# Passage from attention to feed-forward: row scalars two steps earlier, w1 split in two halves, maxima ahead of the first eviction

### What does this kernel compute?

```python
def _layer(x, wqkv, qs, ksc, wo, lg, lb, w1, b1, w2, b2):    # x: 16 sequences of 512 rows, 128 columns; twice
    b, n, _ = x.shape
    h = shift_token(x)                                       # the second 64 columns come from the row before
    q, k, v = jnp.split(h @ wqkv, 3, axis=-1)                # 8 heads of 64
    q, k, v = (to_heads(q), to_heads(k), to_heads(v))
    q = l2norm(q) * qs
    k = l2norm(k) * ksc
    q, k = rotary_xpos(q, k)
    o = local_attention(q, k, v)                             # windows of 64 rows, softmax over 128
    o = o.transpose(0, 2, 1, 3).reshape(b, n, INNER)
    x = x + o @ wo
    h = shift_token(x)
    mu = h.mean(-1, keepdims=True)
    var = h.var(-1, keepdims=True)
    h = (h - mu) / jnp.sqrt(var + 1e-05) * lg + lb
    h = h @ w1 + b1                                          # 128 -> 2 * 341
    a, g = jnp.split(h, 2, axis=-1)
    h = a * jax.nn.gelu(g, approximate=False)
    x = x + h @ w2 + b2
    return x
```

### Which lines change?

- The rows folded ahead of feed-forward are those of 13 sequences, not 14; the other three are folded in feed-forward's steps. `FOLD` is 59, not 61. The first fold and its square lie a step ahead of `FOLD`, and the exchange between neighbours three steps behind it, not two, so that each product with the shift matrix comes a whole step behind what it reads.
- `w1` is split in two halves of 341 columns, in steps 57 and 59 on GpSimd (the high parts in steps 56 and 58 on ScalarE), and no longer in step 66.
- VectorE takes the maxima of tile 63 ahead of the first eviction of `hnT`. That eviction lies in two halves around the first reciprocal, and the `hi` and `lo` parts of `hnT` behind the last reciprocal. TensorE transposes the second sequence's rows behind the first transposes of probabilities and not ahead of them.
- In feed-forward's steps 3 to 7, VectorE does the small operations for the last rows' scalars ahead of the `lo` part of the next `hnT` or of the gate products, and not behind them.

```diff
@@ -312,7 +312,7 @@
                        for a in range(2))
 
 
-        n0 = (SEQS - 2) * TILES
+        n0 = (SEQS - 3) * TILES
         f_root = rz0[:, 0:5 * n0].rearrange("p (n k) -> p n k", k=5)
         f_stepv = rz0[:, 5 * n0:7 * n0].rearrange("p (n k) -> p n k", k=2)
         h_diff = rz1[:, 0:2 * NT]
@@ -374,10 +374,11 @@
         H_STEPS = 5
 
 
-        PARTS = ((0, SEQS - 2), (SEQS - 2, SEQS))
+        PARTS = ((0, SEQS - 3), (SEQS - 3, SEQS))
         MOVE_AT = ((2, 3 * P), (7, 0))
         W1_BANKS = ((3, 4), (5, 6), (0, 2))
-        FOLD = NT - 3
+        FOLD = NT - 5
+        W1_AT = NT - 7, NT - 5
 
         def w1_bank(c, n, h):
 
@@ -537,6 +538,12 @@
                     between()
                 if not t.layer:
                     late_rows(t.n)
+                if t.n in W1_AT:
+                    k = W1_AT.index(t.n)
+                    cols = slice(k * HID, (k + 1) * HID)
+                    pool.wait_ge(w1_hi, 2 * t.layer + k + 1)
+                    nc.gpsimd.tensor_tensor(w1_hl[:, 1, cols].bitcast(F32R), w1_s[:, cols], w1_hl[:, 0, cols],
+                                            ALU.subtract).then_inc(w1_lo, 1)
                 normalise_p(t.back(2), 1)
 
             def late_rows(n):
@@ -690,8 +697,6 @@
                 step(Tile(l, SEQS - 1, TILES - 1), between=lambda: ffn(0, 0))
                 step(Tile(l, SEQS - 1, TILES))
                 ffn(1, 1)
-                pool.wait_ge(w1_hi, l + 1)
-                nc.gpsimd.tensor_tensor(w1_hl[:, 1, :].bitcast(F32R), w1_s[:, :], w1_hl[:, 0, :], ALU.subtract).then_inc(w1_lo, 1)
                 step(Tile(l, SEQS - 1, TILES + 1))
                 seq_steps(pool, 2, 3, ffn, lambda k: step(Tile(l + 1, 0, k)) if l + 1 < DEPTH else None)
 
@@ -756,7 +761,14 @@
             def norms(t):
 
 
-                if t.at(FOLD):
+                if t.n + 1 in W1_AT:
+                    k = W1_AT.index(t.n + 1)
+                    cols = slice(k * HID, (k + 1) * HID)
+                    act.wait_ge(ffn_w_in, 16 * N_FFN_W * (t.layer + 1))
+                    nc.scalar.activation(w1_hl[:, 0, cols].bitcast(F32R), w1_s[:, cols], ACT.Copy).then_inc(w1_hi, 1)
+
+
+                if t.at(FOLD - 1):
                     act.wait_ge(f_diff, t.layer + 1)
                     nc.scalar.activation(h_mom[:, 3, 0:n0, :].rearrange("p n a -> p (n a)"), h_diff[:, 0:2 * n0], ACT.Square,
                                          scale=(DIM / 8.0) ** 0.5).then_inc(f_sq, 1)
@@ -979,8 +991,6 @@
                         step(Tile(l + 1, 0, k))
 
                 evict(Tile(l, SEQS - 1, TILES + 1))
-                act.wait_ge(ffn_w_in, 16 * N_FFN_W * (l + 1))
-                nc.scalar.activation(w1_hl[:, 0, :].bitcast(F32R), w1_s[:, :], ACT.Copy).then_inc(w1_hi, 1)
                 exponents(Tile(l, SEQS - 1, TILES + 1))
                 evict(Tile(l, SEQS - 1, TILES + 2))
                 exponents(Tile(l, SEQS - 1, TILES + 2))
@@ -1325,7 +1335,7 @@
                 nc.vector.bn_stats(h_stats[:, w.n, 0, :], xf[:, w.n, 0:64])
                 nc.vector.bn_stats(h_stats[:, w.n, 1, :], xf[:, w.n, 64:P]).then_inc(h_st, 1)
 
-            def step(t, front=True, rest=True):
+            def step(t, front=True, rest=True, behind_maxima=None):
                 b, e, h, o, w = t.back(1), t.back(2), t.back(3), t.back(4), t.back(5)
 
                 def invert(t, a):
@@ -1414,9 +1424,11 @@
                     dve.wait_ge(wo_done, o.done())
                     if t.at(FOLD):
                         join(t.layer)
-                    if t.at(FOLD + 2):
+                    if t.at(FOLD + 3):
                         neighbours(t.layer, 0)
                     nc.vector.tensor_tensor(xf[:, o.n, :], xf[:, o.n, :], ps[:, 2, 2 * P:3 * P], ALU.add).then_inc(x_attn, 1)
+                if behind_maxima:
+                    behind_maxima()
                 invert(e, 0)
                 if not t.layer:
                     late_rest(t)
@@ -1448,14 +1460,18 @@
                         last_join(l)
                     if n == 8:
                         neighbours(l, 1)
-                    if on(n, 1) and n != 2:
+                    if 4 <= n < 8:
+                        last_roots(l, n - 4)
+                    if on(n, 1) and n > 3:
                         split_hn(g)
                     if on(n, 2):
                         r = g - 2
                         for c in range(CH):
                             if n == 2 and c == 1:
                                 add_last(l)
-                            if n == 2 and c == 2:
+                            if n == 3 and c == 1:
+                                last_moments(l)
+                            if n == 2 and c == 2 or n == 3 and c == 1:
                                 split_hn(g)
                             dve.wait_ge(gelu_done, CH * r + c + 1)
                             late = n == SEQS + 1 and l + 1 < DEPTH
@@ -1481,10 +1497,6 @@
                         end_moments(s - 3, True)
                     if l + 1 == DEPTH and n == SEQS + 3:
                         end_rows()
-                    if n == 3:
-                        last_moments(l)
-                    if 4 <= (n or 0) < 8:
-                        last_roots(l, n - 4)
                     if n == FFN_HEAD - 2 and l + 1 < DEPTH:
                         nc.vector.memset(u_late[CH - 1][96:P, :], 1.0).then_inc(late_ones, 1)
                         rotation(l + 1)
@@ -1512,18 +1524,22 @@
                     rows = slice(NT - 2, NT)
                     nc.vector.tensor_tensor(x1[:, rows, :], x1[:, rows, :], xf[:, rows, :], ALU.add).then_inc(late_sum, 1)
 
-                def evict_hn(s):
+                def evict_hn(s, half):
 
                     g = l * SEQS + s
-                    if s:
-                        dve.wait_ge(hnT_lo, g)
-                    for part, dst, src in ((slice(64, P), slice(0, 1), norm0[64:P, s:s + 1]),
-                                           (slice(0, 64), slice(0, SEQ), ps[0:64, 1, :]),
-                                           (slice(64, P), slice(1, SEQ + 1), ps[64:P, 1, :])):
-                        if dst.stop == SEQ:
-                            dve.wait_ge(hnT_done, g + 1)
-                        last = nc.vector.tensor_scalar(hnT[part, dst], src, lgb_s[part, 0:1], lgb_s[part, 1:2], ALU.mult, ALU.add)
-                    last.then_inc(hnT_in, 1)
+                    if not half:
+                        dve.wait_ge(ffn_w_in, 16 * N_FFN_W * (l + 1))
+                        dve.wait_ge(norm_ready, 2 * l + 1)
+                        if s:
+                            dve.wait_ge(hnT_lo, g)
+                        nc.vector.tensor_scalar(hnT[64:P, 0:1], norm0[64:P, s:s + 1], lgb_s[64:P, 0:1], lgb_s[64:P, 1:2],
+                                                ALU.mult, ALU.add)
+                        dve.wait_ge(hnT_done, g + 1)
+                    part = slice(64 * half, 64 * half + 64)
+                    last = nc.vector.tensor_scalar(hnT[part, half:half + SEQ], ps[part, 1, :], lgb_s[part, 0:1], lgb_s[part, 1:2],
+                                                   ALU.mult, ALU.add)
+                    if half:
+                        last.then_inc(hnT_in, 1)
 
                 def split_hn(g):
 
@@ -1538,16 +1554,14 @@
                     nc.vector.tensor_tensor(xf[:, n, :], xf[:, n, :], ps[:, 2, 2 * P:3 * P], ALU.add).then_inc(x_attn, 1)
 
                 late = [Tile(l, SEQS - 1, TILES + k) for k in (1, 2, 3, 4)]
-                step(late[0], rest=False)
-                dve.wait_ge(ffn_w_in, 16 * N_FFN_W * (l + 1))
-                dve.wait_ge(norm_ready, 2 * l + 1)
-                evict_hn(0)
+                step(late[0], behind_maxima=lambda: evict_hn(0, 0))
+                evict_hn(0, 1)
+                step(late[1], rest=False)
                 dve.wait_ge(hnT_in, l * SEQS + 1)
                 nc.vector.tensor_copy(hnT_hl[:, 0, :].bitcast(F32R), hnT[:, 0:SEQ]).then_inc(hnT_hi, 1)
                 split_hn(l * SEQS + 1)
-                step(late[0], front=False)
-                step(late[1], rest=False)
-                evict_hn(1)
+                evict_hn(1, 0)
+                evict_hn(1, 1)
                 step(late[1], front=False)
                 statistics(late[2].back(5))
                 ffn(2, 2)
@@ -1671,7 +1685,7 @@
                    start=True, stop=True).then_inc(norm_moved, 1)
 
 
-            def step(t, front=True, rest=True, behind_values=None, between=None):
+            def step(t, front=True, rest=True, behind_values=None, behind_first=None, between=None):
                 d, b, h, o = t.back(2), t.back(1), t.back(3), t.back(4)
                 if t.at(4) and not t.layer:
                     pe.wait_ge(on_ready, SEQS)
@@ -1782,6 +1796,8 @@
                         pe.wait_ge(v_in, b.back(1).done())
                     project(2).then_inc(v_done, 1)
                 transpose_p(0)
+                if behind_first:
+                    behind_first()
```

(4 more changed lines are left out.)

### Where does the old version spend its time?

How to read it: one execution, slowest core, us unless ns; L and a number is a source line. 1 busy time by engine, 2 the same in 40 slices (tenths; PEclk the granted TensorE clock), 3 DMA queues, 4 the chain that set the end, 5 groups by cost and what they waited for, 6 DMA issues and landing times.

```text
span 1412.4 us, 42287 instructions
## 1 busy us (share of the span) xinstructions
PE 1358.6 (96%) x15023; PEld 1092.6 (77%) x15023; DVE 1094.9 (78%) x3163; ACT 1175.8 (83%) x3843; POOL 1032.4 (73%) x969
## 2 busy tenths in 40 slices
PE   7999999999999999989998999999999999989997
PEld 6987777777777777777886777777777777777786
DVE  5868889898998888865547888888888888875566
ACT  4768998988999999965556999999999999985685
POOL 5867887888888888772324887888788888782575
PEclk9999999999999999999999999999999999999999
DMA  4101211111111111101001211111111111100112
GB/s 157 54 9 41 55 38 42 36 35 42 36 36 40 38 36 46 33 13 40 0 1 27 56 38 39 40 39 42 37 43 35 42 36 43 36 20 1 31 31 60
DMA packets 73903, 53.91 MB, mean 38 GB/s; under 512 B 40060, under 2 KB 58464, under 8 KB 73696
## 3 DMA queue, kind: packets, MB, share of 16 engines
q1 hardware_dynamic: 72016, 49.70, 14.5%
q10 hardware_dynamic: 1680, 1.52, 0.3%
HBM read 9.26 MB, written 4.19 MB: 10 GB/s over the span
## 4 chain that ended last, share of the span: by engine, by line
PE 70%; ACT 15%; DVE 7%; issue 5%; DMA 2%; POOL 1%; SPq 0%; DVEq 0%; ACTq 0%; POOLq 0%
PE ps L1695 12%; PE ps L1851 9%; ACT prob L729 9%; PE ps L1732 8%; PE ps L1707 8%; PE ps L1756 7%; PE ps L1776 6%; PE ps L1818 5%; PE ps L1871 4%; PE ps L1721 3%; ACT sq L747 2%; PE ps L1796 2%; DMA x<-in_x_dram 2%; DVE x L1127 1%; ACT kT L783 1%
## 5 line engine op out<-in xcount | busy, mean ns | idle before, releaser
L729 ACT ACTIVATE prob<-ps,smax 128x128 f32<-128x128 f32 x1024 | 365.8, 393 | 13.6 <-DVE smax L1346 13.6
L1352 DVE TENSOR_TENSOR sT<-ps,tab 128x512 f32<-128x512 f32 x512 | 325.9, 678 | 39.7 <-ACT sq L747 39.4
L579 POOL TENSOR_TENSOR prob<-prob,rsum 128x512 f32<-128x512 f32 x256 | 266.1, 1040 | 118.1 <-DVE rsum L1338 118.1
L564 POOL TENSOR_TENSOR qk_sum<-sT 128x1024 f32<-128x1024 f32 x128 | 303.4, 2370 | 47.9 <-DVE sT L1352 32.0
L1695 PE MATMUL ps<-wqkv_hl,hT 128*128 128x512 f32 x1152 | 329.5, 412 | 0.0
L572 POOL TENSOR_TENSOR qk_sum<-qk_sum,rn 128x512 f32<-128x512 f32 x256 | 261.8, 1044 | 41.5 <-DVE rn L1409 36.4
L729 ACT ACTIVATION_READ_ACCUMULATOR prob<-ps,smax 128x1 f32 x1024 | 240.3, 235 | 0.0
L1695 PEld LDWEIGHTS ps<-wqkv_hl,hT 128*128 128x128 f32 x1152 | 197.8, 189 | 28.4 <-issue 0.2
L738 ACT ACTIVATE pT<-ps 128x512 f32<-128x512 f32 x256 | 161.9, 633 | 62.1 <-PE ps L1707 61.3
L1346 DVE TENSOR_REDUCE smax<-ps 128x4 f32<-128x512 f32 x256 | 174.5, 682 | 50.4 <-PE ps L1732 50.2
L1707 PE MATMUL ps<-id_f,prob 128*128 128x128 f32 x1024 | 163.8, 283 | 9.9 <-POOL prob L579 6.4
(11 more groups left out here) (217 smaller groups left out, 2482.2 us busy)
## 6 DMA issues: line engine op xcount, KB each, us to landing
vb<-va SPq DMA_DIRECT2D x224, 128.0 KB, 2.3
x<-in_x_dram SPq DMA_DIRECT2D x16, 256.0 KB, 2.8
xpair<-xf SPq DMA_DIRECT2D x64, 64.0 KB
xpair<-xf SPq DMA_DIRECT2D x64, 63.5 KB
out_dram<-x SPq DMA_DIRECT2D x15, 256.0 KB, 2.3
wqkv_s<-in_wqkv_dram SPq DMA_DIRECT2D x1, 768.0 KB, 4.7
wqkv_s<-in_wqkv_dram ACTq DMA_DIRECT2D x1, 768.0 KB, 4.3
w_s<-in_w_dram SPq DMA_DIRECT2D x2, 341.0 KB
```

What stands on the lines that cost most here:

```text
L564: nc.gpsimd.tensor_tensor(qk_sum[:, :, :], qk_c[:, :, :], qk_s[:, :, :], ALU.add).then_inc(summed, 1)
L579: nc.gpsimd.tensor_tensor(part, part, rsum[:, a * PAIRS:(a + 1) * PAIRS].unsqueeze(2).to_broadcast([P, PAIRS, P]), ALU.mult).then_inc(pn_r ...
L729: last = nc.scalar.activation(prob[:, j, :], ps[:, 3 + a, i * P:(i + 1) * P], ACT.Exp, bias=smax[:, j:j + 1], accum_out=psum_p[:, j:j + 1])
L1352: return nc.vector.tensor_tensor(dst[:, w, :].rearrange("p a (h d) -> p a h d", d=DH)[:, :, :, to:to + n], ps[:, w, :].rearrange("p a (h d ...
```

### How fast was the old version?

| what | value |
|---|---|
| median of 3 runs | 1415.96 us (1414.85 to 1418.33) |
| the profiled execution | 1414.24 us, span 1412.4 us |
| busy share of the span | PE 96%, ACT 83%, DVE 78%, POOL 73% |
| 612 to 621 us (9.00 us) | PE busy 8.24, ACT 6.74, DVE 7.27, POOL 8.84, granted clock 1.00 |
| 621 to 630 us (9.00 us) | PE busy 6.21, ACT 6.51, DVE 3.85, POOL 4.82, granted clock 0.81 |
| 630 to 640 us (10.00 us) | PE busy 10.00, granted clock 1.00 |
| VectorE from 615.82 us | eviction of the first `hnT` 0.28 and 1.64 us, its `hi` copy 0.97, its `lo` subtraction 1.41 |
| GpSimd from 619.62 us | subtraction for the low part of `w1`, whole width, 2.08 us |
| ScalarE from 616.72 us | copy for the high part of `w1`, whole width, 0.77 us |
| `prob` by the reciprocal sums on GpSimd (L579) | 1040 ns one; idle before 118.1 us in all, all of it for the sums |

### What did the forecast say?

TensorE, busy for 96% of the span, was taken to set the pace. Savings of 2 x (1.1 + 0.8 + 0.6 - 0.2) + 0.6 = 5.2 us gave 1410.7 us, between 1405.5 and 1414.8.

### Did it help?

Faster: a run takes 0.95% less time than it did.

The changed kernel took 1402.13 us (median; 1402.08 to 1402.51) against 1415.4 us before (1414.36 to 1418.33): 13.3 us less, a ratio of 0.9905 with a 95% interval of 0.9892 to 0.9917. That is faster, as forecast, but two and a half times the 5.2 us that the sum gave, and outside the range. The profiled execution has a span of 1400.1 us, against 1412.4.

A forecast was written before the change was run, and what follows sets the result against it.

The forecast's parts named there:

- the seam: Attention's end: maxima taken first start 1.6 us earlier, TensorE's waits of 2.05 and 0.74 us shrink; 0.8 us a layer.
- the early weight split: Steps 57 and 59: lands in GpSimd's idle time, but ScalarE gains two copies in a tight stretch; costs 0.2 us a layer.
- step 3: Feed-forward: TensorE's 1.81 us wait for a gate product shrinks with the low part behind the first; 0.6 us a layer.
- 0.6 us for the clock: First feed-forward product: 2.91 us in one layer, 1.65 in the other; a shorter gap may end that, half the time.
- Two waits before the shift products: Before the products that move row scalars: waits of 0.54 and 0.62 us both go; 1.1 us a layer.
- The risk named as the strongest: First rows' low part 2 us later than counted, split delays attention another microsecond; 1418 us; slower with 0.07.

### Why was the prediction wrong: one place not read, the clock behind waits left almost out, one wait that was no path?

**Main cause.** The kernel became 13.3 us faster (1415.4 to 1402.13) because VectorE's new order shortened or removed TensorE's waits at three places of each layer, and because TensorE's clock then fell less often behind these places. The places are the seam, where attention's last steps meet the first feed-forward product, and feed-forward's steps 3 and 8. With all three orders put back, and only the earlier fold and the early weight split kept, the kernel took 1416.29 us against 1414.9 before. With only the old fold put back it kept the whole gain, at 1401.83 us. One by one, step 3's order put back alone cost 5.9 us, the seam's 4.3 and that of the last scalars, for which step 8 waits, 2.3.

**The step that failed.** The prediction said that in the passages TensorE idles only where its rows name a wait, and took the sum of those waits for the gain, with 0.6 us for the clock. So it put step 8 at nothing. Between the two profiled executions, step 8 became 2.3 us shorter in the first layer and 4.0 in the second, 6.3 of the 12.3 us between the spans. The stretches that the sum did count became 5.3 us shorter, where it had 5.2. That agreement is in part luck: the fold gave 0.2 us a layer and not 1.1, step 3 gave 1.3 and not 0.6, and these two errors largely cancel. It also holds for these two executions only: with the seam's or step 3's order put back, the profiles show slow products there in both layers.

**Half of it is waits, half is clock.** The waits that the timeline names for TensorE, from 575 to 700 us and from 1220 to 1345 us, add up to 17.0 us in the profile before and 11.2 us after: 5.8 us. The mean granted clock of the two profiled executions is 0.993 and 0.997; the missing 0.007 of 1412.4 us and 0.003 of 1400.1 us are 9.9 and 4.2 us, so about 5.7 us (an estimate: the clock is given to three places). Together that is 11.5 of the 12.3 us between the spans. In the rows it shows as products of one shape at two speeds: 12 of `w1`'s products took 3.0 us where the clock was 1.00, and 4.3 and 5.5 us behind the waits in step 8, in stretches of 0.79 and 0.62. With the step-3 order put back, one stretch of 4 us from 642 to 646 us has a granted clock of 0.50. The Trainium skill ("TensorE: Matmul & The Clock Gate", Part 1) gives the clock gate's two states as 1.2 and 2.4 GHz. The trace agrees as far as it can be read: 0.50 and 1.00 are these two levels, and values between them can be read as means over stretches that hold both.

**Two waits before the shift products, counted with 1.1 us a layer: worth 0.2.** These products move the row scalars by one row. The prediction took every wait of TensorE for path. Both waits went, but with the old fold in the otherwise changed kernel the time was 1401.83 us, no slower, and the stretch from tile 50's output product to tile 61's, in which both stand, took 88.2 us a layer against 88.0. TensorE came earlier to places where it then waited for GpSimd and ScalarE: four waits of 0.20, 0.32, 0.41 and 0.34 us, 1.27 us in all, stood in the first layer where the kernel with the old fold has none. The two waits that went were 0.54 and 0.62 us. The 0.2 us a layer that the prediction charged for the early weight split do not show: with the old fold and the early split, that stretch took 88.2 us in each layer, and 88.4 and 88.2 us in the kernel before.

**The seam, counted with 0.8 us a layer: mechanism right, price too low.** The maxima started earlier and the waits fell from 2.05 and 0.74 us to 1.58 and 0.20, 1.0 us a layer. (By the prediction's own figures, 625.69 less about 625.0, the term would have been 0.7.) But the old order alone cost 4.3 us. Over the profiled executions of the kernels before and after and of six variants between them, the first product behind the long waits (2.05 and about 0.5 to 0.7 us) was slow in 7 of 8 passages, behind the short ones in 1 of 8. The prediction gave the clock there 0.6 us, and said that a shorter gap might end it. The one profile of the changed kernel did not show that (2.88 us again in the first layer, 1.62 in the second), the other kernels with the short waits did.

**Step 3, counted with 0.6 us a layer: under-sized.** With the low part behind the first gate product the wait fell from 1.8 to 1.06 us, about as counted; a second wait of 0.38 us, for the last rows' moments, went as well and was not counted. Between the two profiles step 3 became 1.3 us shorter a layer, with the clock at full speed in both. The old order put back alone cost 5.9 us. In its profiled execution step 3 took 18.2 and 16.6 us, against 15.7 in the kernel before, so about 3.5 us of it were slow products (an estimate from these figures). In the profile before, the clock had held behind this wait in both layers, so nothing in that page showed the price. Over eight passages with the wait of 1.8 us products behind it were slow in 4 (in one of these only behind a further wait of 1.31 us), over eight with 1.06 us in none.

**Step 8, not counted at all.** The prediction read the first passage up to about 640 us and, of the second, only some rows. The wait of 1.37 and 1.80 us for the last rows' scalars stood at 678 and 1322 us in the profile before, with 12 products behind it that took 4.3 and 5.5 us and not 3.0. The diff moves exactly these scalars ahead. Alone, in the kernel before, that move was worth 3.8 us; undone alone in the changed kernel it cost 2.3.

**The risk named as the strongest** was that the low part of the first rows would come too late, since VectorE runs slowly beside GpSimd. It did run slowly: 1.41 us with GpSimd at work, 0.69 us a few steps later. But it ended at 623.40, and the first product, whose engine transposed probabilities until then, started at 623.55 with no wait in its row.

**What stays open.** In a given execution it can't be said behind which wait the clock will fall: with the scalars put back it fell behind a wait of 1.38 us and held behind one of 1.82, and with the scalars alone moved ahead it fell behind one of 0.95 us. So the shares of the three places depend on the executions. Only their sum is known better: 12.5 us one by one, 14.2 together, of which about 1.9 us come from one VectorE operation that took 1.04 us instead of 0.18 in both layers, for no reason that the runs show. The early weight split was not undone by itself.

### What carries over to other kernels?

Follow a diff to the end of what it moves: each operation that it puts ahead has a reader, and the reader's wait is to be looked up in the trace, in every layer, before the sum is made. Put a price on a wait of TensorE not by its length alone, but by the products behind it as well, read in several executions if there are any: here each microsecond of wait taken away gave about two. And a wait on the engine that bounds most of the kernel isn't yet path: where the next steps wait for GpSimd and ScalarE, 1.2 us taken away a few steps ahead came back as four smaller waits.

### What did the runs show of the hardware that had not been expected?

- The clock fell behind short waits, and not each time. With the old order in step 3, a wait of 1.81 us in front of its product was followed by a stretch at 0.50 of the full clock. Products behind that wait were slow in 4 of 8 passages, behind waits of 1.06 us at the same place in none of 8. In step 8 they were slow behind waits of 1.37 to 1.82 us in 4 of 6 passages, and behind 0.95 us in 1 of 5.
- The spread between executions of one kernel goes with it. Before, 13 runs of one comparison lay between 1412.85 and 1416.96 us, the shortest at a mean granted clock of 0.994, the longest at 0.991; after, four runs lay between 1402.08 and 1402.51 us at 0.997 to 0.998.
- VectorE's subtraction for the low part, with both inputs in on-chip memory, took 1.41 us while GpSimd multiplied the probabilities and the rows, and 0.69 us while GpSimd had nothing to do. The Trainium skill ("SBUF — State Buffer", Who interferes with whom) says that a VectorE instruction with two SBUF inputs contends with a GpSimd instruction that reads SBUF; the trace agrees.
